# A decoder layer on one core: cross-attention preparation moved in among the last batch's causal heads

### What is the reference?

```python
# causal attention, 16 heads of 32, rotary on 24 of 32
weights = softmax(where(causal, -inf, q @ k.T / sqrt(32)));  out = weights @ v
x = layernorm(x + out)
# cross-attention over ctx; keys and values are ctx itself
scores = coef * (x @ Wq.T) @ ctx.T          # coef from gate, beta_q, beta_k, log_tau
scores = scores - max(scores); thr = top_k(scores, 54)[..., -1:]
att = softmax(where(scores < thr, -inf, scores))
x = layernorm(x + (att @ ctx) @ W_o.T)
# 8 experts with a router, two of them with low-rank additions
x = layernorm(x + ffn(x))
```

### What was edited?

The last batch's heads and the first part of the cross-attention become one list on each engine. `cT` stands among heads 3 to 7, `wo` among heads 12 to 15, `A` right behind the last `pv`. The split of W_q into halves (`wqw`) moves earlier, and the scalar coefficients are worked out ahead of the first batch. Heads 11, 13 and 15 put their `bk` scores into the banks of the maxima, and from head 11 on a `bk` waits for the exponential of two heads before. The banks of the first cross tiles are chosen anew. The DMA of the first context is issued earlier.

```diff
+A_LAST_PE = steps("""
+    bk.0 bq.5 q1.0 k1.0 bk.1 q1.1 bq.6 k1.1 q1.2 bk.2 k1.2 pv.0 bq.7 q1.3 bk.3 k1.3 mT.1 bq.8 pv.1 bk.4 bq.9 pv.2 bq.10 b:cT.0 pv.3
+    bq.11 bk.5 b:cT.1 bq.12 bk.6 mT.2 b:cT.2 pv.4 bq.13 bk.7 b:cT.3 bq.14 pv.5 bk.8 pv.6 bk.9 bq.15 pv.7 bk.10 pv.8 bk.11
+    mT.3 pv.9 bk.12 b:wo.0 bk.13 pv.10 pv.11 b:wo.1 bk.14 pv.12 b:wo.2 bk.15 pv.13 b:wo.3 pv.14 pv.15
+    b:A.0 b:A.1 b:xT.0 b:A.2 b:xT.1 b:A.3 b:sc.0 b:xT.2 b:sc.1 b:xT.3 b:sc.2 b:sc.3 b:CW.0 b:CW.1 b:CW.2 b:CW.3
+""")
+A_LAST_ACT = steps("""
+    exp.0 k1.0 exp.1 hi.0 k1.1 hi.1 k1.2 exp.2 pv.0 hi.2 k1.3 exp.3 pv.1 exp.4 hi.4 pv.2 ln.0 b:cT.0 pv.3 exp.5 hi.5 b:cT.1 exp.6
+    b:cT.2 pv.4 hi.6 exp.7 b:cT.3 pv.5 wqw.0 exp.8 pv.6 hi.8 exp.9 pv.7 hi.9 exp.10 pv.8 hi.10 exp.11 pv.9 b:wo.0 exp.12
+    pv.10 hi.12 exp.13 pv.11 hi.13 b:wo.1 exp.14 pv.12 hi.14 b:wo.2 exp.15 pv.13 b:wo.3 pv.14 pv.15 b:A.0 b:A.1 b:xT.0 b:A.2
+    b:xT.1 b:A.3 fin:ln.0 b:sc.0 b:xT.2 b:sc.1 b:xT.3 b:sc.2 b:sc.3 b:CW.0 b:CW.1 b:first.0 b:first.1 b:CW.2 b:CW.3
+""")
+A_LAST_DVE = steps("""
+    max.5 q1.0 q1.1 res.0 lo.0 q1.2 max.6 res.1 q1.3 max.7 res.2 mT.1 max.8 max.9 res.3 max.10 lo.4 max.11 ln.0 max.12 mT.2 max.13 lo.6
+    max.14 comb.0 max.15 lo.8 mT.3 wqw.0 comb.1 b:wo.0 lo.12 b:wo.1 comb.2 lo.14 b:wo.2 b:wo.3 comb.3 fin:res.0 fin:res.1 fin:res.2
+    b:xT.0 fin:res.3 b:xT.1 fin:ln.0 b:xT.2 b:xT.3 b:first.0
+""")
...
+FIRST_BANK = {"cT": (6, 7, 6, 7),
+              "wo": (6, 6, 6, 6),
+              "A": (0, 1, 2, 3),
+              "xT": (4, 5, 4, 5),
+              "sc": (6, 7, 0, 1),
+              "CW": (2, 3, 4, 5)}
+SECOND_SET = (11, 13, 15)
...
+        def score_bank(b, i):
+
+            return max_ps if isinstance(b, int) and b == B - 1 and i in SECOND_SET else st_ps
...
-                        pe.wait_ge(exp_done, own * H + (i + FREE))
+                        score = score_bank(b, i)
+                        if score is max_ps:
+                            pe.wait_ge(max_done, B * H * 4 + FREE)
+                        apart = isinstance(b, int) and b == B - 1 and i >= min(SECOND_SET)
+                        pe.wait_ge(exp_done, own * H + (i - apart + FREE))
...
-            cross(B_FIRST, None, 0, [])
-            for k in ("wo", "A", "CW", "xT", "sc"):
+            for n, u in enumerate(A_LAST_PE):
+                if mixed(u):
+                    if u == ("b:A", 0):
+                        pe.wait_ge(exp_done, B * H + FREE)
+                    wait_bank(A_LAST_PE, n, B - 1, B, A_PE)
+                    cross([mixed(u)], None, 0, [])
+                else:
+                    heads(A_LAST_PE, B - 1, B, A_PE, n, n + 1)
```

More of the change, by code:

```diff
@@ L144 @@
 A_FIN = [("res", t) for t in range(TT)] + [("ln", 0)]
+A_LAST_PE = steps("""
[15 more added lines that the diff above has]
+""")
+A_LAST_POOL = steps("""
+    lo.1 lo.2 lo.5 b:cT.0 b:cT.1 b:cT.2 b:cT.3 lo.9 lo.10 lo.13 b:A.0 b:A.1 b:A.2 b:A.3 b:CW.0 b:CW.1 b:CW.2 b:CW.3
+""")
+FIRST_BANK = {"cT": (6, 7, 6, 7),
[5 more added lines that the diff above has]
+SECOND_SET = (11, 13, 15)
+LAST_BANK = {**A_BANK, **{"b:" + k: n for k, n in FIRST_BANK.items()}}
 def _four(kind, *ts):
@@ L177 @@
 """)
-B_FIRST = [(k, t) for k in ("cT", "A", "wo") for t in range(4)]
-B_FIRST += [("xT", 0), ("xT", 1), ("sc", 0), ("xT", 2), ("sc", 1), ("xT", 3), ("sc", 2), ("sc", 3), ("first", 0), ("first", 1)]
-B_FIRST += [("CW", t) for t in range(4)]
 B_LAST = steps("""
@@ L517, in wait_low, with b_bank, mixed @@
                 eng.wait_ge(p_lo_pool, b * len(LOW_POOL) + (LOW_POOL.index(i) + 1 + FREE))
-        def b_bank(u):
-            return banks[:, B_BANK[u[0]][u[1]], :]
+        def b_bank(u, own):
+            first = own == 0 and u[0] in FIRST_BANK
+            return banks[:, (FIRST_BANK if first else B_BANK)[u[0]][u[1]], :]
+        def mixed(u):
+            return (u[0][2:], u[1]) if u[0].startswith("b:") else None
         def count(b, u):
@@ L681, in load_context @@
                 sp.dma_start(c_raw[:, :, :], a["ctx"][b].rearrange("(t p) d -> p t d", p=P)).then_inc(ctx_loaded, 16)
+            sp.wait_ge(a_ready["row"], a_upto(B - 1, ("row", 2 * TT - 1)))
+            load_context(0)
             for k in ("q1", "k1"):
@@ L687, in _ @@
             sp.dma_start(raw_q[:, :, :], a["W_qkv"][0:D].rearrange("(t p) n -> p t n", p=P)).then_inc(bq_loaded, 16)
-            load_context(0)
             sp.dma_start(raw_o[:, :, :], a["W_o"].rearrange("(t p) n -> p t n", p=P)).then_inc(bo_loaded, 16)
@@ L691, in _ @@
             load_x(x_res, B - 1, res_loaded)
-            sp.wait_ge(st_ready, B * H + FREE)
             sp.wait_ge(bw_lo, 1)
@@ L800, in _ @@
                 heads(A_POOL, b, b + 1)
-            heads(own_part(A_POOL, A_NEXT), B - 1, None)
             def cross(seq, nxt):
@@ L832, in _ @@
                 pool.memset(rank[:, e:e + 1], float(E - e)).then_inc(ranks, 1)
-            cross([u for u in B_FIRST if u[0] in COPIED], 0)
+            for u in A_LAST_POOL:
+                if mixed(u):
+                    cross([mixed(u)], 0)
+                else:
+                    heads([u], B - 1, None)
             cross(B_BODY_POOL, 1)
@@ L930, in idle_columns, with wait_bank @@
                     nc.tensor.matmul(banks[:, 4, 0:P], ident16[:, :], ident16[:, :], start=True, stop=True)
+            def wait_bank(seq, n, b, nxt, earlier):
+                v, before = bank_before(LAST_BANK, seq, n, earlier)
+                if v is None:
+                    return
+                if mixed(v):
+                    pe.wait_ge(b_drained[mixed(v)[0]], upto(0, mixed(v)))
+                else:
+                    of = nxt if v[0] in A_NEXT else b
+                    pe.wait_ge(a_drained[A_KIND.get(v[0], v[0])], a_upto(of - 1 if before else of, v))
             def heads(seq, b, nxt, earlier, first=0, end=None):
@@ L940, in heads @@
                         bank, done = a_bank(u), a_ready[A_KIND.get(k, k)]
[L941 to L944, removed]
+                        wait_bank(seq, n, b, nxt, earlier)
                     if k == "xT":
@@ L1017, in heads @@
                             o = OFF[TT - t]
-                            nc.tensor.matmul(st_ps[:, o:o + w], kcT[0:K3 + G, i, t * P:(t + 1) * P],
+                            nc.tensor.matmul(score[:, o:o + w], kcT[0:K3 + G, i, t * P:(t + 1) * P],
                                              qcT[0:K3 + G, i, t * P:S], start=True, stop=False)
-                            mm = nc.tensor.matmul(st_ps[:, o:o + P], identb[:, :], mask_kq[:, :], start=False, stop=True)
+                            mm = nc.tensor.matmul(score[:, o:o + P], identb[:, :], mask_kq[:, :], start=False, stop=True)
                         mm.then_inc(st_ready, 1)
@@ L1079, in _ @@
                 heads(A_PE, b, b + 1, A_PE)
[L1080 to L1086, removed]
             def cross(seq, b, nxt, earlier, first=0, end=None):
@@ L1099, in cross @@
                             pe.wait_ge(b_drained[v[0]], upto(of - 1 if before else of, v))
-                        bank = b_bank(u)
+                        bank = b_bank(u, own)
                     if k == "cT":
@@ L1143, in cross @@
                         three(bank, lambda x, i: attT[:, t % 2, x, i, :], lambda y, i: cw[:, y, i, :], 4, b_ready[k])
-            cross(B_FIRST, None, 0, [])
-            for k in ("wo", "A", "CW", "xT", "sc"):
+            for n, u in enumerate(A_LAST_PE):
+                if mixed(u):
+                    if u == ("b:A", 0):
+                        pe.wait_ge(exp_done, B * H + FREE)
+                    wait_bank(A_LAST_PE, n, B - 1, B, A_PE)
+                    cross([mixed(u)], None, 0, [])
+                else:
+                    heads(A_LAST_PE, B - 1, B, A_PE, n, n + 1)
+            for k in ("q1", "k1", "mT", "pv"):
+                pe.wait_ge(a_drained[k], a_upto(B - 1, (k, A_PER[k] - 1)))
+            for k in ("cT", "wo", "A", "CW", "xT", "sc"):
                 pe.wait_ge(b_drained[k], upto(0, (k, 3)))
@@ L1278, in heads @@
                             act.wait_ge(a_ready["pv"], a_upto(of, ("pv", before)))
-                        nc.scalar.activation(pf[:, i % 2, :], st_ps[:, 0:TRI], ACT.Exp,
+                        nc.scalar.activation(pf[:, i % 2, :], score_bank(b, i)[:, 0:TRI], ACT.Exp,
                                              scale=1.0 / (SQ * SQ * math.sqrt(HD))).then_inc(exp_done, 1)
@@ L1323, in _ @@
                     heads([u], None, 0)
[L1324 to L1332, removed]
             act.wait_ge(s_loaded, 96)
@@ L1338, in _ @@
             scaled(wr16[:, :, 0:E], wr_raw[:, :, :], SW).then_inc(wr_step, 1)
+            heads(own_part(A_ACT, ("res", "ln")), 0, 1)
+            with act.Fori(1, B - 1) as b:
+                heads(A_ACT, b, b + 1)
             def slice_scaled(q):
@@ L1371, in cross @@
                         act.wait_ge(b_ready[k], upto(own, u))
-                        scaled(copy, b_bank(u), scale).then_inc(b_drained[k], 1)
```

(38 more changed lines are left out.)

### What does the profiler show before the change?

One profiled execution on the slowest core, in us unless ns is written; L12 is line 12 of the kernel. 1 busy time (PEld: TensorE's weight loads), 2 busy tenths in 40 slices (PEclk: granted clock), 3 DMA queues, 4 the chain that ended last, 5 costly groups with the idle time before them and its releaser, 6 DMA issues.

```text
span 1631.9 us, 27939 instructions
## 1 busy us (share of the span) xinstructions
PE 1467.7 (90%) x10440; PEld 900.5 (55%) x10440; DVE 1186.2 (73%) x2030; ACT 900.4 (55%) x1452; POOL 767.6 (47%) x693
## 2 busy tenths in 40 slices
PE   6898888988789898587999999999999999999984
PEld 3466666666544454243665666566656665666554
DVE  4677786878459999967776677666766676667657
ACT  4367585766444553555455556555655565556542
POOL 5355362712212323888374447444744564456422
PEclk9899998988599999788999999999999999999997
DMA  9500010003011110120010001000100011000002
GB/s 288 213 27 2 28 53 28 27 28 104 27 52 52 52 52 1 64 66 13 27 40 26 27 27 38 28 27 27 39 27 27 27 32 34 27 27 29 11 1 103
DMA packets 68170, 74.69 MB, mean 46 GB/s; under 512 B 9020, under 2 KB 46524, under 8 KB 67016
## 3 DMA queue, kind: packets, MB, share of 16 engines
q1 hardware_dynamic: 67464, 68.73, 13.1%
q10 hardware_dynamic: 576, 4.19, 0.7%
HBM read 49.66 MB, written 10.49 MB: 37 GB/s over the span
## 4 chain that ended last, share of the span: by engine, by line
PE 66%; DVE 12%; issue 8%; POOL 6%; ACT 4%; DVEq 0%; ACTq 0%; POOLq 0%
PE banks L1185 48%; PE banks L920 6%; PE banks L1034 2%; PE banks L1018 2%; DVE nmf L1574 2%; PE banks L979 2%; PE banks L996 2%; POOL xsum L824 1%; ACT pf L1279 1%; POOL xsum L821 1%; DVE top L1706 1%; DVE wk L1702 1%; PE banks L1020 1%; DVE attf L1713 1%; POOL xc L829 1%
## 5 line engine op out<-in xcount | busy, mean ns | idle before, releaser
L1185 PE MATMUL banks<-xc,w 128*128 128x512 f16 x2688 | 588.8, 381 | 15.7 <-ACT banks L1228 15.7
L1185 PEld LDWEIGHTS banks<-xc,w 128*128 128x128 f16 x2688 | 263.7, 98 | 335.3 <-ACT banks L1228 21.1
L1185 PE MATMUL banks<-wd,mid 128*128 128x256 f16 x2688 | 296.6, 273 | 4.8 <-ACT banks L1228 2.8
L1185 PEld LDWEIGHTS banks<-wd,mid 128*128 128x128 f16 x2688 | 262.8, 98 | 39.3 <-ACT banks L1228 3.1
L897 POOL TENSOR_TENSOR mid<-m,mid 128x512 f16<-128x512 f32 x64 | 74.8, 1168 | 315.2 <-ACT mid L1228 315.2
L1228 ACT ACTIVATE banks<-banks 128x512 f32<-128x512 f32 x192 | 108.3, 578 | 186.5 <-PE banks L1185 186.5
L897 POOL TENSOR_TENSOR mid<-msum,mid 128x512 f16<-128x512 f32 x128 | 185.6, 1469 | 1.3 <-ACT mid L1228 1.3
L1519 DVE SCALAR_TENSOR_TENSOR w<-stage,w 128x512 f16<-128x512 f32 (+1 forms) x56 | 62.1, 1148 | 104.6 <-ACT w L1228 104.6
L1228 ACT ACTIVATE mid<-msum 128x512 f16<-128x512 f32 x128 | 81.0, 633 | 85.5 <-DVE msum L1889 29.2
L795 POOL TENSOR_TENSOR plo<-pf,phi 128x1280 f16<-128x1280 f32 x24 | 63.9, 2667 | 115.8 <-ACT phi L1228 115.6
L1574 DVE TENSOR_REDUCE nmf<-banks 128x1 f32<-128x512 f32 (+3 forms) x256 | 107.3, 481 | 10.3 <-PE banks L998 9.9
(11 more groups left out here) (255 smaller groups left out, 2961.5 us busy)
## 6 DMA issues: line engine op xcount, KB each, us to landing
stage<-w_fold SPq DMA_DIRECT2D x24, 256.0 KB, 3.0
stage<-in_Wg SPq DMA_DIRECT2D x24, 256.0 KB, 3.3
stage<-in_Wu SPq DMA_DIRECT2D x24, 256.0 KB, 3.2
stage<-in_Wd SPq DMA_DIRECT2D x24, 256.0 KB, 2.9
vcat<-vnext SPq DMA_DIRECT2D x8, 528.0 KB, 3.4
x_in<-in_x SPq DMA_DIRECT2D x4, 1024.0 KB, 6.5
x_res<-in_x SPq DMA_DIRECT2D x4, 1024.0 KB, 5.6
c_raw<-in_ctx SPq DMA_DIRECT2D x4, 1024.0 KB, 5.6
```

The source lines that it names most:

```text
L1185: mm = nc.tensor.matmul(out, l(x, i), r(y, i), start=start and i == 0 and j == 0, stop=stop and i == k - 1 and j == 2, skip_group_check=True)
```

### How long did it take before?

| what | value |
|---|---|
| median of three runs | 1636.22 us |
| the profiled execution's own time | 1633.74 us |
| its span | 1631.9 us |
| TensorE busy | 1467.7 us (90%) |
| VectorE busy | 1186.2 us (73%) |
| ScalarE busy | 900.4 us (55%) |
| GpSimd busy | 767.6 us (47%) |

### Did it help?

About level: a run takes 0.40% less time than it did.

The changed kernel takes 1624.91 us (median of 13 runs, 1622.09 to 1631.48) against 1634.07 us for the kernel before beside it. The ratio is 0.9960 with a 95% interval of 0.9947 to 0.9972: about 6.5 us faster, which is within 1%. One of the 13 runs before took 4082.29 us, and the ratio is taken over the fast runs alone, so it differs from that of the medians, which lie 9.2 us apart. The forecast of 1619 us was a gain of 17 us; the median lies inside its range of 1609 to 1630 us, but by the ratio the gain is less than half of what was forecast.

The account below looks back on a forecast made before the run. VectorE was taken as the limit up to 396 us; from there to 435.5 us no engine was full and heads waited in a ring. Terms of -8, -5, -6 and +2 summed to -17 us, giving 1619 us, range 1609 to 1630.

Parts of the forecast that it names:

- The context tiles out of the way, -8 us: Behind the last head: 8.30 us of context transposes, copies and subtractions move among earlier heads; key products follow the last value product.
- The output weight's transposes and a faster first score product, -5 us: Between key products' end (456.1 us) and first score product (462.05 us): transposes leave, 12 matmuls taking 5.28 us speed up.
- The heads' tail, -6 us: Last batch's late heads: query weight split leaves the chain, exponentials overlap for heads 11 to 15, four weight transposes come in.
- no longer stands in the heads' chain: Query weight's split, 4 us from 423.61 us, was to stop delaying the last batch's heads.
- The clock was named as what decides this term: Last batch's heads: a high clock shrinks value products of 4.23 us, gain nears 25 us; 0.5 leaves about 11 us.
- low-clock case: Last batch's heads: clock stays at 0.5, TensorE's own work fills the stretch, leaving a gain of about 11 us.
- third term: Last batch's late heads: query weight split off the chain and overlapped exponentials, less four weight transposes; -6 us.
- The alternating banks: Heads 11 to 15 of the last batch: about 6 us of exponentials overlap.
- What the four output weight transposes cost in the tail: Among the last batch's late heads: the inserted weight transposes cost some 4 us at the low clock.
- The context tiles among the heads, +2 us: VectorE-bound stretch of the last batch's heads: context transposes, their copies and the lists' waits on each other cost 2 us.
- The way to slower that was named: Last batch's heads: mixed lists block in order, inserted tiles delay exponentials and maxima, clock falls too; some 1645 us, slower chance 0.04.
- The gain arrives at the end: After the first selection at 472.56 us nothing is touched, so the gain should reach the end nearly whole.

### Why the prediction missed the size

The kernel became 6.5 us faster (ratio 0.996, 0.9947 to 0.9972) where 17 us were forecast. The main cause: the work that was taken out from behind the last head shortened the way to the first selection by 13.9 us, about the 13 us forecast, but the heads among which it was put became 5.0 us longer instead of 4 us shorter (56.46 to 61.48 us from head 4's exponential to the last output copy). Two things did that: the context tiles and the query weight's high half cost 6.0 us among the heads where 2 were priced, and a wait for the query weight's low half kept the last heads at 37.30 us, where 32.65 were reached with that one step moved.

- **The context tiles out of the way, -8 us, held.** With the tiles alone put back behind the last head the stretch from the heads' end to the selection grew from 23.25 to 32.28 us, 9.0 us, and the kernel was back at 0.9997 of the time before. The 8.30 us from which the term came were not context work only, as the forecast read them: VectorE was busy 7.32 us of them, with the last heads' residual and layer norm, and that work still follows the heads.
- **The output weight's transposes and a faster first score product, -5 us, held.** That stretch was 37.12 us before; with the context tiles back it is 32.28, and the difference, 4.8 us, is what the rest of the change gives there. The first score product started 2.7 us behind the key products instead of 5.9, and took 2.75 us for 12 matmuls instead of 5.28. Some of that is the clock of the execution: with four copy slots, one for each context tile, it took 4.44 us and the stretch 24.2; with these and the low half of the query weight moved ahead, 4.11 and 24.6 us.
- **The heads' tail, -6 us, failed.** From head 8's exponential to the last copy it was 38.29 us before and 37.30 after: -1.0. The step that failed is that the query weight's split "no longer stands in the heads' chain". Its high half left, but VectorE's list put the low half behind its copy of the last four heads' transposed maxima, for which it stood idle 4.85 us; there the low half took 3.73 us beside GpSimd, and 2.29 before the change; and ScalarE waited 3.65 us for it ahead of head 12's exponential. ScalarE's first output weight step brought this wait along from its old place, where the low half had long been done; no run takes the wait out. With the low half moved ahead of that copy the tail took 32.65 us, 5.6 us less than before, near the forecast -6. From head 11's exponential to the last copy it was 21.96 us with this move and 21.08 with four copy slots beside it, against 25.46 to 26.58 in the four executions without the move that also had both sets of banks. So the traces show the wait; the times do not yet. The ratio with the move alone, 0.9955 (0.9938 to 0.9973), is not told from the changed kernel's, and with the copy slots beside it, 0.9928 (0.9907 to 0.9949), the intervals just overlap.
- **The clock was named as what decides this term; it is a part of it.** In the changed kernel the clock was granted at 0.68 over the tail and head 11's value product took 4.49 us; with the low half moved it was 0.82 and the product took 2.77. But with four copy slots alone the clock was 0.79, and the tail still took 36.15 us. The forecast's low-clock case, a third term that vanishes and a gain of about 11 us, came near the result by luck: there TensorE's own work was to fill the stretch at 0.5, while TensorE was busy 29.75 of 37.30 us at 0.68 and the term was lost to the wait. The Trainium skill, "TensorE: Matmul & The Clock Gate", Part 1, has two levels, 1.2 and 2.4 GHz. The trace agrees: the same product took 2.22 us where the granted clock was 1.00 and 4.49 us where it was 0.50.
- **The alternating banks were not worth the 6 us in the kernel as changed.** With one set of banks the tail took 37.45 us against 37.30. With the copy slots and the moved low half in, taking the second set away lengthened it from 31.76 to 39.99 us (timed 0.9928 to 0.9953, intervals overlapping); 3.4 us of this lie ahead of head 11's exponential, where the instructions are the same and the clock was granted at 0.57 instead of 0.84, and 4.8 us behind it (21.08 to 25.90). So in these traces the alternation pays only once head 12 no longer waits for the low half, and moving the low half pays only with the alternation; the times do not show this. What the four output weight transposes cost in the tail, priced at 4 us, no run separates.
- **The context tiles among the heads, +2 us, were mis-sized.** From head 4's exponential to head 8's it took 18.17 us before and 24.18 after: +6.0. With the tiles back it took 19.36, so 4.8 us are their place, and 1.2 us are the high half of the query weight, which ScalarE works out there. The way to slower that was named, lists that block each other in order, is what happened, on a smaller scale: ScalarE's copy of tile 2 waited 2.01 us for a copy slot that GpSimd had not freed, and TensorE stood 3.55 us for that copy. A slot for each tile gave back 1.2 us of the stretch in the mean: 21.87 to 23.76 us in three executions with the slots, 24.00 to 24.18 in three without. A second part seen in the traces is the layer norm's scaling, 4.21 us beside GpSimd where it took 1.92. With the slots in, it lies on the chain to head 7's exponential with 2.3 of the 3.5 us that were left there; but moving it only let another instruction meet GpSimd, and head 7's exponential came no earlier.
- **The gain arrives at the end, as forecast.** From the first selection on the two traces take 1159.3 and 1160.5 us.

The terms as measured are -9.0, -4.8, -1.0 and +6.0: a sum of -8.9 us by the traces before rounding, where the forecast had -8, -5, -6 and +2.

### What carries over to other kernels?

When steps of one stage are put among another's, price the last stage's saving and the host's slowdown separately, and follow every inserted step to its buffer, its bank and the step in front of it in each engine's list: here 13.9 us were won and 5.0 given back, and a copy slot, a shared bank, a scaling beside GpSimd and one step behind the wrong wait have a part in that. A step brings its written waits along: one that cost nothing at its old place can hold up the whole list at the new one. A double buffer can show no worth while something else holds the same chain, as in the traces here, so an alternation that measures nothing should be measured again once the longer wait is gone.

### What did the runs show of the hardware?

A VectorE instruction that starts while GpSimd works can be held until GpSimd is done. The last of four equal scalings took 2.84 us where the first three took 0.46 each, beside a GpSimd subtraction of 2.88 us. Beside such subtractions a scaling of 16 elements took 1.47 us instead of 0.17, a combination of 512 elements 1.84 us instead of 0.69, and the query weight's low half 3.73 us instead of 2.28. They ended 0.3, 0.03, 0.5 and 2.1 us behind the subtraction, each within its usual duration of it. The maxima, which VectorE reads from PSUM, took 1.67 us beside GpSimd and 1.68 without. The Trainium skill, "GPSIMD Engine Reference", section 8, says that GpSimd shares its SBUF interfaces with VectorE and contends with VectorE instructions in a two-port mode or with two SBUF inputs. The traces agree for the combination and the low half, which have two SBUF inputs, and give the size; in which mode the scalings ran no run here shows.

A wait ahead of TensorE's work went with more than its own length. With the query weight's low half moved, head 12's exponential came 2.3 us earlier (5.55 to 3.22 us behind head 11's), and the tail shrank by 4.7 us. Another 1.7 us of that is head 11's value product. It took 4.27 to 4.49 us in the four executions in which TensorE stood idle 2.7 to 3.0 us ahead of it, and 2.77 and 2.43 us in the two in which the low half came earlier and no idle time of 0.5 us or more stood ahead of it. That the idle time brought the lower clock is not shown: in three other executions, the one before the change among them, the clock was at 0.50 already when head 11's exponential began.
